# Local transformer: attention products with the values stationary, probabilities normed before they are turned

**Trace summary.** How to read it: one execution, slowest core, us unless ns; L and a number is a source line. 1 busy time by engine, 2 the same in 40 slices (tenths; PEclk the granted TensorE clock), 3 DMA queues, 4 the chain that set the end, 5 groups by cost and what they waited for, 6 DMA issues and landing times.

```text
span 699.8 us, 20907 instructions; the slowest of 8 cores (699.3 to 699.8 us)
## 1 busy us (share of the span) xinstructions
PE 644.5 (92%) x8822; PEld 478.4 (68%) x8822; DVE 471.1 (67%) x1040; ACT 370.7 (53%) x711; POOL 220.0 (31%) x208
## 2 busy tenths in 40 slices
PE   6898988899989989999899999999999999999884
PEld 4344554788855645444588888888888888888774
DVE  4464556566555476542778888888888888888754
ACT  4655344445333242435346666666677666766563
POOL 3201111000010023222465446555445554544510
PEclk9999999999999999999999999999999999999999
DMA  8990000000000000000001223223322222311110
GB/s 243 315 310 5 0 1 1 1 2 1 1 1 0 1 0 2 1 1 1 24 2 33 67 55 91 73 73 78 96 78 63 81 79 65 85 45 41 33 33 13
DMA packets 12765, 36.67 MB, mean 52 GB/s; under 512 B 2432, under 2 KB 2944, under 8 KB 12288
## 3 DMA queue, kind: packets, MB, share of 16 engines
q1 hardware_dynamic: 12672, 35.34, 17.6%
HBM read 26.48 MB, written 0.20 MB: 38 GB/s over the span
## 4 chain that ended last, share of the span: by engine, by line
PE 53%; issue 16%; ACT 15%; DVE 7%; POOL 4%; POOLq 2%; DVEq 1%; ACTq 1%
PE ps L1791 9%; PE ps L1904 4%; PE ps L1855 3%; PE ps L1801 3%; ACT L2160 3%; PE ps L1364 3%; ACT L2190 2%; PE ps L1891 2%; PE ps L901 2%; PE ps L948 2%; ACT lt_gl L2165 2%; PE ps L1386 2%; ACT lt_pr L2124 2%; PE ps L1398 1%; POOLq L1736 1%
## 5 line engine op out<-in xcount | busy, mean ns | idle before, releaser
L1735 POOL TENSOR_TENSOR lt_qb<-lt_qa,lt_qb 128x1024 f32<-128x1024 f32 x36 | 85.1, 2365 | 125.1 <-DVE lt_qb L2268 125.1
L195 POOL TENSOR_SCALAR x<-x,shift 128x128 f32<-128x128 f32 x24 | 16.7, 709 | 222.4 <-DVE mv L132 222.4
L1791 PE MATMUL ps<-w_layer,lt_xT 128*128 128x128 f32 x576 | 75.6, 281 | 3.0 <-ACT lt_xT L2075 2.9
L1740 POOL TENSOR_TENSOR lt_rot<-lt_qb,lt_rr 128x1024 f32<-128x1024 f32 x36 | 68.5, 1901 | 28.9 <-ACT lt_rr L324 27.2
L1791 PEld LDWEIGHTS ps<-w_layer,lt_xT 128*128 128x128 f32 x576 | 68.5, 192 | 7.8 <-ACT lt_xT L2075 5.3
L118 PE MATMUL ps<-xnT,tables 128*128 128x512 f32 (+4 forms) x178 | 64.6, 484 | 6.7 <-DVE mv L132 6.7
L2265 DVE TENSOR_TENSOR lt_qa<-ps,lt_rope 128x1024 f32<-128x1024 f32 x36 | 43.9, 1220 | 31.5 <-ACT lt_sq L2082 31.5
L2082 ACT ACTIVATE lt_sq<-ps 128x1024 f32<-128x1024 f32 x36 | 36.9, 1024 | 46.6 <-PE ps L1791 46.5
L118 PEld LDWEIGHTS ps<-xnT,tables 128*128 128x128 f32 x178 | 27.8, 190 | 28.3 <-DVE mv L132 14.1
L2268 DVE TENSOR_TENSOR lt_qb<-ps,lt_rope 128x512 f32<-128x512 f32 x72 | 46.0, 680 | 0.0
L2248 DVE TENSOR_REDUCE lt_ss<-lt_sq 128x16 f32<-128x1024 f32 x36 | 43.5, 1208 | 0.0
(11 more groups left out here) (301 smaller groups left out, 1465.5 us busy)
## 6 DMA issues: line engine op xcount, KB each, us to landing
w_layer<-in_layers SPq DMA_DIRECT2D x18, 512.0 KB, 4.5
lt_vals<-lt_vals SPq DMA_DIRECT2D x36, 128.0 KB
lt_vals<-lt_vals SPq DMA_DIRECT2D x60, 64.0 KB
w_layer<-in_layers SPq DMA_DIRECT2D x6, 576.0 KB, 4.4
w_sublayer<-in_weights SPq DMA_DIRECT2D x1, 3076.0 KB, 29.8
w_sublayer<-in_weights SPq DMA_DIRECT2D x1, 2560.0 KB, 21.5
w_layer<-in_layers SPq DMA_DIRECT2D x6, 384.0 KB, 3.7
tables<-in_tables SPq DMA_DIRECT2D x1, 1779.0 KB, 14.0
```

Of the source, the lines that this page charges most:

```text
L1735: pool.tensor_tensor(qb[:, c], qa[:, c], qb[:, c], ALU.add)
L1740: pool.tensor_tensor(rot[:, c].rearrange(heads, c=HD), qb[:, c].rearrange(heads, c=HD), rr[:, c].unsqueeze(2).broadcast_to([P, HEADS, HD]) ...
L1791: last = pe.matmul(ps[:, qk_bank(n, c) + half, at:at + P], turned_input(n), weights(n).qkv[:, a * BANK + at:a * BANK + at + P], start=True ...
```

**Starting point.**

| | us |
|---|---|
| median of 3 runs | 701.49 |
| lowest, highest | 701.09, 772.64 |
| profiled execution: its own time | 701.09 |
| its span, slowest core | 699.8 |
| spans of all cores | 699.3 to 699.8 |
| mean granted TensorE clock | 0.996 to 0.999 |

**Reference program.**

```python
DIM, DEPTH, HEADS, DIM_HEAD, WINDOW, QK_SCALE = 128, 6, 16, 64, 32, 8.0

def local_attention(q, k, v):              # q, k, v in windows of 32 tokens
    bk2, bv2 = look(bk), look(bv)          # own window and the one before: 64 keys
    sim = jnp.einsum('bhwie,bhwje->bhwij', bq, bk2) * QK_SCALE
    sim = jnp.where(mask, -jnp.finfo(sim.dtype).max, sim)
    attn = jax.nn.softmax(sim, -1)
    return jnp.einsum('bhwij,bhwje->bhwie', attn, bv2)

def attn_layer(x, Wqkv, qs, ksc, Wo):
    q, k, v = jnp.split(x @ Wqkv, 3, -1)   # then 16 heads each
    q, k = l2norm(q) * qs, l2norm(k) * ksc
    q, k = rotated(q), rotated(k)          # rotary tables, scaled
    return local_attention(q, k, v) @ Wo

def ffn_layer(x, g, bln, W1, b1, W2, b2):
    hg = layernorm(x, g, bln) @ W1 + b1
    a, gate = jnp.split(hg, 2, -1)
    return a * jax.nn.gelu(gate, approximate=False) @ W2 + b2

for i in range(DEPTH):
    x = attn_layer(shift_tokens(x), ...) + x
    x = ffn_layer(shift_tokens(x), ...) + x
```

**Change tried.** The products with the values change sides: the values (64 x 64) are now stationary and the turned probabilities (64 x 32) move, so that the attention comes out with the head's channels on the partitions, as the output projection takes it. The turn of the attention on TensorE and its buffer go away. The division by the sums moves ahead: the exponentials are written to PSUM in two halves, VectorE sums them there and multiplies them by the inverse sums into the buffer of the probabilities, half by half, and TensorE turns each half as it comes. The products with the values go over windows outermost and alternate between two pairs in each PSUM bank. The orders of the calls on TensorE, ScalarE and VectorE change too; the projection of the values is cut into other pieces.

```diff
+        def powers(n, half):
+            return ps[:, s_bank(n) + half, :].rearrange("p (h c) -> p h c", c=KEYS)
...
+            def value_pieces(n):
+                left = [(0, P), (P, P)] if n == LAST else [(0, BANK // 2)]
+                return left + ([(BANK // 2, BANK // 2)] if n == LAST - 1 else [(BANK // 2, P), (BANK // 2 + P, P)])
...
-                for at in (0, BANK // 2):
+                for at, width in value_pieces(n):
...
-            def turn_probs(n):
-                pe.wait_ge(S.exp_ready, n + 1)
-                for p in range(PAIRS):
+            def turn_probs(n, half):
+                pe.wait_ge(S.pr_ready, 2 * n + half + 1)
+                for p in range(4 * half, 4 * half + 4):
...
             def weigh_values(n, half):
...
-                for p in range(4 * half, 4 * (half + 1)):
-                    for v in range(WINDOWS):
-                        own = slice(v * WIN, v * WIN + WIN)
-                        for odd in range(2):
-                            h = own_head(odd)
-                            last = pe.matmul(ps[own, s_bank(n) + odd, p * HD:(p + 1) * HD], prT[h, p, own], vals[h, n % 2, v, p, :], start=True, stop=True)
+                for v in range(2 * half, 2 * half + 2):
+                    own = slice(v * WIN, v * WIN + WIN)
+                    for a in range(4):
+                        at = a * P + v * WIN
+                        for p in (a, a + 4):
+                            for odd in range(2):
+                                h = own_head(odd)
+                                last = pe.matmul(ps[h, s_bank(n) + p // 4, at:at + WIN], vals[h, n % 2, v, p, :], prT[h, p, own], start=True, stop=True)
...
-            def turn_attention(n):
-                pe.wait_ge(S.att_ready, n + 1)
-                for p in range(PAIRS):
-                    last = pe.transpose(ps[:, s_bank(n) + p // 4, (p % 4) * P:(p % 4 + 1) * P], att[:, p].rearrange("p o c -> p (o c)"), core.ident[:])
-                last.then_inc(S.att_turned, 1)
... the loop on TensorE
                 scores(n - 2, 0)
+                shift(n - 3)
                 scores(n - 2, 1)
                 project(n - 1, 1, 0)
+                project(n - 1, 1, 1)
                 turn_ffn(n - 3)
-                project(n - 1, 1, 1)
                 turn(n - 1, 0, 0)
                 turn(n - 1, 0, 1)
                 gate_up(n - 3)
-                turn_probs(n - 2)
                 project_values(n - 1, 0)
                 project_values(n - 1, 1)
+                turn_probs(n - 2, 0)
+                turn_probs(n - 2, 1)
                 down(n - 3)
                 weigh_values(n - 2, 0)
                 enter(n)
                 weigh_values(n - 2, 1)
                 project(n, 0, 0)
                 project(n, 0, 1)
-                turn_attention(n - 2)
+                project_out(n - 2, 0)
                 turn(n - 1, 1, 0)
                 turn(n - 1, 1, 1)
-                project_out(n - 2, 0)
                 project_out(n - 2, 1)
                 mask_scores(n - 1)
-                shift(n - 2)
... ScalarE
-                act.activation(probs(n), probs(n), ACT.Exp, scale=QK_SCALE).then_inc(S.exp_ready, 1)
+                for half in range(2):
+                    act.activation(powers(n, half), probs(n)[:, 4 * half:4 * half + 4].rearrange("p a o c -> p (a o) c"), ACT.Exp, scale=QK_SCALE).then_inc(S.exp_ready, 1)
... its loop
-                take_values(n - 1, 1)
                 preload LN_EXP
+                take_x(n)
                 inverse_norms(n - 1, 1)
-                take_x(n)
+                take_output(n - 2)
                 squares(n, 0)
-                take_output(n - 2)
                 take_keys(n - 1)
                 inverse_norms(n, 0)
                 inverse_deviation(n - 2)
+                squares(n, 1)
                 take_ffn(n - 2)
-                squares(n, 1)
+                exponentials(n - 1)
                 take_queries(act, act.copy, n, 0, S.q_low_ready)
-                exponentials(n - 1)
                 gelus(n - 2)
+                take_values(n, 0)
+                take_values(n, 1)
                 take_probs(act, act.copy, n - 1, 0, S.pr_low_ready)
-                take_values(n, 0)
... VectorE
-            def invert_sums(n):
-                dve.wait_ge(S.exp_ready, n + 1)
-                dve.tensor_reduce(top[:, n % 2, 1], probs(n).rearrange("p a o c -> p (a o) c"), AX_X, ALU.add)
+            def normalise_probs(n):
+                dve.wait_ge(S.exp_ready, 2 * n + 2)
+                dve.tensor_reduce(top[:, n % 2, 1].rearrange("p (a h) -> p a h", a=2), ps[:, s_bank(n):s_bank(n) + 2, :].rearrange("p a (h c) -> p a h c", c=KEYS), AX_X, ALU.add)
                 dve.drain()
                 dve.reciprocal(top[:, n % 2, 2], top[:, n % 2, 1])
                 dve.drain()
-            def take_outputs(n):
-                dve.wait_ge(S.o_psum, n + 1)
-                dve.wait_ge(S.att_turned, n)
-                dve.tensor_tensor(att[:].rearrange("p a o c -> p o a c"), banks(n, HD),
-                                  top[:, n % 2, 2].rearrange("p (a o) -> p o a", o=2).unsqueeze(3).broadcast_to([P, 2, PAIRS, HD]),
-                                  ALU.mult).then_inc(S.att_ready, 1)
+                for half in range(2):
+                    dve.tensor_tensor(probs(n)[:, 4 * half:4 * half + 4].rearrange("p a o c -> p (a o) c"), powers(n, half),
+                                      top[:, n % 2, 2, 8 * half:8 * half + 8].unsqueeze(2).broadcast_to([P, 8, KEYS]), ALU.mult).then_inc(S.pr_ready, 1)
... its loop
+                add_ffn(n - 3)
                 sum_squares(n - 1, 1)
-                add_ffn(n - 3)
-                invert_sums(n - 2)
-                take_outputs(n - 2)
+                products(n - 1, 1)
+                sum_squares(n, 0)
+                add_attention(n - 2)
                 products(n, 0)
-                add_attention(n - 2)
-                sum_squares(n, 0)
                 statistics(n - 2)
+                find_largest(n - 1)
                 normalise_ffn(n - 2)
                 shift_scores(n - 1)
                 take_queries(dve, dve.tensor_copy, n, 1, S.q_high_ready)
-                products(n, 1)
+                normalise_probs(n - 1)
+                hidden(n - 2)
                 take_probs(dve, dve.tensor_copy, n - 1, 1, S.pr_high_ready)
-                hidden(n - 2)
```

More of the change, by code:

```diff
@@ L1569, in local_transformer @@
         top = sb("top", [P, 2, 3, HEADS])
-        att = sb("att", [P, PAIRS, 2, HD])
         prT = sb("prT", [P, PAIRS, P])
@@ L1583, in local_transformer @@
                    q_products k_products q_rotated k_rotated q_turned k_turned q_low_ready q_high_ready kT_ready v_psum v_ready s_psum
-                   shifted exp_ready pr_turned pr_low_ready pr_high_ready o_psum att_ready att_turned attT_ready y_psum z1_ready f_shifted var_ready
+                   shifted exp_ready pr_turned pr_ready pr_low_ready pr_high_ready o_psum attT_ready y_psum z1_ready f_shifted var_ready
                    rstd_ready nrm_ready f_turned fT_ready gu_psum gelu_ready hid_ready down_psum zb_ready z_ready""".split()
@@ L1614, in take_probs @@
                 return
-            eng.wait_ge(S.pr_turned, n + 1)
+            eng.wait_ge(S.pr_turned, 2 * n + high + 1)
             eng.wait_ge(S.o_psum, n)
@@ L1816, in project_values @@
                 piece_here(pe, n, 0)
-                for at in (0, BANK // 2):
+                for at, width in value_pieces(n):
                     for odd in range(2):
                         first = 2 * INNER + odd * BANK + at
-                        last = pe.matmul(ps[64 * odd:64 * odd + 64, v_bank(n) + pair, at:at + BANK // 2], turned_input(n)[:, KEYS * pair:KEYS * (pair + 1)],
-                                         weights(n).qkv[:, first:first + BANK // 2], start=True, stop=True)
+                        last = pe.matmul(ps[64 * odd:64 * odd + 64, v_bank(n) + pair, at:at + width], turned_input(n)[:, KEYS * pair:KEYS * (pair + 1)],
+                                         weights(n).qkv[:, first:first + width], start=True, stop=True)
                 last.then_inc(S.v_psum, 1)
@@ L1858, in scores @@
                     last.then_inc(S.s_psum, 1)
-            def turn_probs(n):
+            def turn_probs(n, half):
                 if not exists(n):
                     return
-                pe.wait_ge(S.exp_ready, n + 1)
-                for p in range(PAIRS):
-                    last = pe.transpose(ps[:, s_bank(n) + p // 4, (p % 4) * P:(p % 4 + 1) * P], probs(n)[:, p].rearrange("p o c -> p (o c)"), core.ident[:])
+                pe.wait_ge(S.pr_ready, 2 * n + half + 1)
+                for p in range(4 * half, 4 * half + 4):
+                    last = pe.transpose(ps[:, s_bank(n) + half, (p % 4) * P:(p % 4 + 1) * P], probs(n)[:, p].rearrange("p o c -> p (o c)"), core.ident[:])
                 last.then_inc(S.pr_turned, 1)
@@ L1970, in _ @@
             warm(1, 7)
```

(106 more changed lines are left out.)

2 lines of the change are left out of this document (removed).

**Effect.** The edit cost 15.8% of the run time.

The change makes the kernel slower: the ratio of the time after to the time before is 1.158, with a 95% interval of 1.155 to 1.161. Two undisturbed runs after took 810.49 and 814.26 us, where the quickest before took 701.09.

A forecast was written before the change was run, and what follows sets the result against it. TensorE paces the old 18.90 us step; afterwards a ring through VectorE and GpSimd's rotation of k makes 23.5 to 24 us, near 5 more. Fifteen steps add about 73 us, the ends cancel: likeliest 774 us, range 748 to 804.

The forecast's parts named there:

- a ring through GpSimd's rotation of k: Loop: k's products come behind the norming, closing a once-a-step ring through GpSimd's 2.36 + 1.90 us and the turn of k.
- The length of the ring: Loop of the local transformer: one step would take 23.5 to 24 us, against 18.90 before.
- the wait ahead of the norming: Loop, VectorE: some 0.9 us waiting for the exponentials before the 2.9 us of norming.
- From the search for the largest to k's sum of squares: Loop, first part of the step: 6.73 us before the change, about 9.5 after.
- from there on: Loop, from k's sum of squares: products of k, GpSimd 4.5, turn, projection, residual, q's products and statistics, together 14.0 us.
- long before: Loop of the kernel before: GpSimd had k's result long before TensorE turned k at 520.97.
- near 5: Loop: growth of one step over 18.90 us; fifteen steps give about 73 us.
- the ends about cancel: Outside the fifteen loop steps: the ends of the program add about nothing to the total.
- the products keep their number: TensorE's products with the values: 128 before and after the change, with no added time put down.
- TensorE and VectorE would each stand idle some 5 us a step: Loop: both engines wait some 5 us a step for GpSimd's rotation.
- eight turns fewer: Loop, TensorE: eight turns of the attention go away, 8 x 0.13 = 1.0 us a step at most.

**Why the prediction was right in its direction and too small.**

**The main cause, as measured: the order of the calls sets the step, not the new products.** A step of the loop went from 18.90 to 24.28 us, and fifteen steps make 84.3 of the 106.8 us by which core 0 is longer. The step is as long as a ring through VectorE, GpSimd's rotations of q and of k, and TensorE's turns of both. With half of the products with the values left out of the changed kernel a step at full clock still took 24.27 us (there was one such, and a first pass that took 23.06 with and without), and with all of them made cheaper by a layout over four places of the array 24.28. With VectorE's products of k alone put back ahead of the copy of q it took 22.57 us, and with TensorE's second half of the output projection alone put back ahead of the turn of k 22.5 to 22.8 us. With the late order put on the old kernel, and its cheap products kept, a step took 25.42 us, there with the old division in the ring in place of k's rotation. How much of the 5.4 us a full return to the old order would give back was not run: TensorE's 20.45 busy us allow, by estimate, 3.8 at most.

**That a ring through GpSimd's rotation of k would set the step: right.** The forecast said that VectorE works in order, that k's products would come behind the norming and the things after it, and that the residual would hold up q's products. The turns of q and k waited for the rotations 54.6 us in all, and before 0.4. The Trainium skill says in "Perfetto Trace Analysis", Tensor Engine Instruction, that ScalarE, VectorE and GpSimd take their instructions strictly in the order given. The trace agrees: VectorE stood 1.88 us at the attention residual, with q's products, whose input was ready, behind it.

**The length of the ring: 23.5 to 24 us forecast, 24.28 measured, 11 us of the miss.** The step that failed is the wait ahead of the norming, put down as 0.9 us for the exponentials. In the trace VectorE waits 2.26 us there, for the turn of q, which waits for GpSimd: q's products now end only 0.6 us before the search for the largest starts. From the search for the largest to k's sum of squares it is 10.6 us where the forecast had 9.5, and from there on 13.65 where it had 14.0. So q's rotation is in the ring as well as k's, 4.5 us each, and the forecast had only k's. The trace of the kernel before showed already that q had nothing to spare (core 4):

```profile
507.57 1.90 POOL L1740 TENSOR_TENSOR lt_rot<-lt_qb,lt_rr 128x1024 f32<-128x1024 f32 x1 [0.20 <-issue]
...
509.61 1.04 PE L1801 MATMUL ps<-tables,lt_rot 128*128 128x128 f32 x8
```

The rotation of q ended at 509.47 and its turn began 0.14 us later. The forecast's remark that GpSimd had k's result "long before" its turn was generous too: it ended 1.26 us ahead of it (519.71 against 520.97). The forecast then used "near 5" for a step; 5.38 and the three steps with a granted clock of 0.93 (1.2 us more each) gave 84.3 us against its 73.

**That the ends about cancel: the step that failed most, by 22 us.** The forecast gave no reason for it. The passage out of the loop has the same order as the loop and was 5.8 us longer. From the last search for the largest to the end it took 45.3 us in place of 29.1. There the products with the values are in the chain, twice 128 of them, and they took 7.04 us each time where the old ones took 1.50 and 1.51:

```profile
765.73 1.97 PE L1874 MATMUL ps<-tables,lt_pr 128*128 128x128 f32 x8 [3.98 <-DVE lt_pr L2305]
...
768.42 7.04 PE L1891 MATMUL ps<-lt_prT,lt_vals 64*64 64x32 f32 x128 [0.72 <-issue]
```

That is 11.1 of the 16.1 us. Two things multiply: the price at full clock, 30 ns for 11, and the clock. TensorE stood 3.98 us while VectorE normed the probabilities, and from 765 us to about 788 the granted clock was 0.50, the lower of its two levels (1.2 GHz), so that a product took 55 ns. At 30 ns the two sets would have taken 3.9 us each, so by estimate some 4.7 of the 11.1 us are the price and the rest the clock, which also stretched the two turns of the probabilities from 1.1 to 1.97 us. The Trainium skill says in "TensorE: Matmul & The Clock Gate", Part 1, that the clock is held at half by default and that activity releases it. The trace agrees in part: the clock fell in a wait and came back at about 788.6, during the output projection, but work as such did not bring it back, as TensorE was busy 14.28 of the 15 us from 770 to 785 and the clock stayed at 0.50. With half of the products left out this stretch took 37.4 us, and each set 3.62 us at the same low clock.

**That the products keep their number, and so their cost: wrong.** The forecast counted 128 before and 128 after and gave them no price. They cost 11 ns each before and 30 ns after. The old ones go round eight places of the array (two halves of rows, four quarters of columns), the new ones round two. With the output of every other pair sent to the other half of the PSUM partitions, and nothing else changed, the new ones go round four places and cost 16 ns. The Trainium skill says in "TensorEngine Tiling (Array Packing)", Tiling Modes, that the array splits into four tiles of 64 x 64 or eight of 64 x 32, which work independently; the traces agree, with 30 ns over two places, 16 over four and 11 over eight, and the diagonal that the new output needs uses only two of the four. The figure over eight is from other shapes (64 x 32 weights, 64 columns moved), so what the shapes do by themselves is not parted from it. In the loop as changed this price costs nothing, since it fills a wait. With k's products put back ahead, leaving out half of the products brought a step from 22.57 to 20.65 us: repairing the order would bring it to light.

**That TensorE and VectorE would each stand idle some 5 us a step, waiting for the rotations: too much, for TensorE above all.** TensorE waited 2.06 us for q and 1.54 us for k. The dearer products took 2.5 us of the idle time. VectorE was idle 8.3 us of the 24.28, which is 5.1 more than before; 2.26 us of it were behind the rotation of q and 1.88 behind that of k.

**Why eight turns fewer bring nothing.** They are some 0.9 us of TensorE's work, the products take back 2.5, and neither counts while the step is set by the ring. TensorE is 2.1 us busier in a step; the half microsecond that the two do not account for was not traced.

**What to carry to other kernels.**

Where engines work in order, a new call is paid for by where it puts the calls behind it: follow one result round the step, through every engine and back to itself, and count the slow engine each time it comes up. When one input of a ring is late, look at its twin too. Count small matrix products by how many places of the array they go round, and price the ends of the program by themselves, since what fills a wait in the loop stands in the chain there.

**What the runs showed of the hardware.**

- 64-row float32 products cost 11 ns each over eight places (64 x 32 weights, 64 columns moved), 16 ns over four and 30 ns over two (both 64 x 64 weights, 32 columns moved). Only the step from two to four has all else equal.
- A granted clock of 0.50 lasted from 765 to about 788.6 us although TensorE was busy 14.28 of the 15 us from 770 to 785, with small products for most of it.
- The granted clock fell inside steps in which TensorE was still busy for most of the time. A step with 0.93 took 0.6 to 1.5 us more, so that work left out of TensorE did not shorten the whole: with half of the products left out most steps ran at 0.93 or 0.87 and took 24.9 to 26.7 us. What tips it stays open: with k's products ahead nearly all steps ran at 0.93, and with half of the products left out besides most ran at 1.00, though TensorE waited up to 2.1 us for a rotation in both.
